# The third sign of an attention tile moved behind the next logits' second copy and the first turned block

## What was changed

In ScalarE's row, the second copy of the next tile's logits and the copy of the first turned block now stand ahead of the third sign. The other engines' rows, the work and the buffers are the same, in both passes.

```diff
@@ -1319,10 +1319,10 @@
                 sign(t - 1, 0)
                 take(t + 1, 0)
                 sign(t - 1, 1)
+                take(t + 1, 1)
+                take_turned(t - 1, 0)
                 sign(t - 1, 2)
                 sign(t - 1, 3)
-                take(t + 1, 1)
-                take_turned(t - 1, 0)
                 take_turned(t - 1, 1)
                 exponentials(t, 0)
                 exponentials(t, 1)
```

## The program it belongs to

```python
def _top_p_attention(X, W1, W2, W3):
    q = X @ W1.T @ W2.T
    k = X @ W3.T
    logits = q @ k.T / TAU
    probs = jax.nn.softmax(logits, axis=-1)
    idx = jnp.argsort(-probs, axis=-1)
    sp = jnp.take_along_axis(probs, idx, axis=-1)
    cs = jnp.cumsum(sp, axis=-1)
    keep_sorted = cs - sp < TOP_P
    rows = jnp.arange(probs.shape[0])[:, None]
    mask = jnp.zeros(probs.shape, dtype=bool).at[rows, idx].set(keep_sorted)
    A = probs * mask
    return A / jnp.maximum(A.sum(-1, keepdims=True), 1e-12)
...
for n in range(STEPS):
    A = _top_p_attention(Xa, W1, W2, W3)
    Xf = R @ Xf
    Xa = A @ Xa
    Z = Z + Xf @ U1[n].T + Xa @ U2[n].T
```

## Baseline

| | before |
|---|---|
| time, median of 3 runs | 3194.76 us (3190.47 to 3196.48) |
| the profiled execution's own time | 3193.93 us |
| its span | 3192.2 us |
| PE busy | 1819.1 us (57%) |
| DVE busy | 2207.2 us (69%) |
| ACT busy | 1312.1 us (41%) |
| POOL busy | 1307.7 us (41%) |
| L1283 ACT, copies of turned blocks | 300.7 us in 512, 602 ns each; idle before them 261.1 us, 260.8 of it until L1366 on PE |
| L1254 POOL, products with the mask | 599.3 us in 256, 2361 ns each; idle before them 591.2 us |
| L1366 PE, turning | 319.8 us in 2048; idle before them 80.5 us, 77.1 of it until L1254 on POOL |

### Its profile

How to read it: one execution, slowest core, us unless ns; L and a number is a source line. 1 busy time by engine, 2 the same in 40 slices (tenths; PEclk the granted TensorE clock), 3 DMA queues, 4 the chain that set the end, 5 groups by cost and what they waited for, 6 DMA issues and landing times. The chain is left out here.

```text
span 3192.2 us, 39726 instructions
## 1 busy us (share of the span) xinstructions
PE 1819.1 (57%) x12781; PEld 1510.0 (47%) x12781; DVE 2207.2 (69%) x5788; ACT 1312.1 (41%) x1934; POOL 1307.7 (41%) x817
## 2 busy tenths in 40 slices
PE   4787678888888689999999971222114010211100
PEld 4787446666666368878878860022114010211100
DVE  4888678878887288888888863788853434746533
ACT  2333268888887166676677640111002000100100
POOL 0000048766876146666665455011110227054273
PEclk9999889999998899999999985566557555555655
DMA  8999400000000132223322220000002111031110
GB/s 314 423 424 424 168 2 5 5 5 5 8 6 5 29 102 93 93 91 93 93 91 92 93 84 12 0 2 2 1 3 80 45 48 50 7 117 53 37 48 27
DMA packets 88727, 261.47 MB, mean 82 GB/s; under 512 B 21408, under 2 KB 48608, under 8 KB 75840
## 3 DMA queue, kind: packets, MB, share of 16 engines
q1 hardware_dynamic: 72640, 232.76, 20.3%
q0 software_dynamic: 15872, 26.12, 3.0%
HBM read 241.36 MB, written 17.47 MB: 81 GB/s over the span
## 5 line engine op out<-in xcount | busy, mean ns | idle before, releaser
L1254 POOL TENSOR_TENSOR l_prob<-l_prob,l_logit 128x1024 f32<-128x1024 f32 x256 | 599.3, 2361 | 591.2 <-ACT l_logit L1274 585.9
L1377 PE MATMUL l_acc_ps<-rows,l_turned 128*128 128x129 f32 x4096 | 572.7, 287 | 50.1 <-ACT l_turned L1283 50.0
L1377 PEld LDWEIGHTS l_acc_ps<-rows,l_turned 128*128 128x128 f32 x4096 | 527.2, 201 | 66.2 <-ACT l_turned L1283 66.2
L1430 DVE MAX8 l_cand<-l_logit 128x8 f32<-128x128 f32 x2048 | 402.3, 276 | 9.4 <-ACT l_logit L1266 4.0
L1283 ACT ACTIVATE l_turned<-l_turn_ps 128x512 f32<-128x512 f32 x512 | 300.7, 602 | 261.1 <-PE l_turn_ps L1366 260.8
L1366 PE MATMUL l_turn_ps<-unit_matrix,l_prob 128*128 128x128 f32 x2048 | 319.8, 286 | 80.5 <-POOL l_prob L1254 77.1
L1366 PEld LDWEIGHTS l_turn_ps<-unit_matrix,l_prob 128*128 128x128 f32 x2048 | 245.4, 147 | 156.8 <-POOL l_prob L1254 111.2
L167 PE MATMUL nb_r_ps<-rows,nb_adj_t 128*128 128x129 f32 x2048 | 254.2, 288 | 103.5 <-DMA nb_adj_t<-adj_tiles 103.5
L1293 ACT ACTIVATE l_prob<-l_logit,l_neg_top 128x1024 f32<-128x1024 f32 x256 | 292.9, 1149 | 19.0 <-DVE l_neg_top L1438 19.0
L167 PEld LDWEIGHTS nb_r_ps<-rows,nb_adj_t 128*128 128x128 f32 x2048 | 249.0, 203 | 108.5 <-issue 55.9
L1353 PE MATMUL l_logit_ps<-k_t,q_t 64*128 64x512 f32 x1024 | 275.0, 636 | 11.1 <-ACT l_logit L1266 8.1
(11 more groups left out here) (325 smaller groups left out, 3042.5 us busy)
## 6 DMA issues: line engine op xcount, KB each, us to landing
adj_rows<-adj SPq DMA_DIRECT2D x32, 2048.0 KB, 19.2
nb_adj_t<-adj_tiles SPq DMA_DIRECT2D x64, 1024.0 KB, 14.8
l_adj_t<-adj_tiles SPq DMA_DIRECT2D x128, 512.0 KB, 3.9
xa_dram<-l_out_tile SPq DMA_DIRECT2D x64, 64.0 KB, 3.7
kv_dram<-kv SPq DMA_DIRECT2D x1, 4096.0 KB, 12.4
hp_dram<-hp SPq DMA_DIRECT2D x1, 2112.0 KB, 9.6
o_number<-columns SPq DMA_DIRECT2D x1, 2048.0 KB, 10.8
pl_number<-columns SPq DMA_DIRECT2D x1, 2048.0 KB, 7.9
```

Of the source, the lines that this page charges most:

```text
L1254: nc.gpsimd.tensor_tensor(p[:, wide(c)], p[:, wide(c)], mask[:, wide(c)], ALU.mult).then_inc(kept_ready, 1)
L1377: last = nc.tensor.matmul(acc_ps[:, :], turned[g % 2][:, a * P:(a + 1) * P], rows[:, 4 * g + a, :], start=(g == 0 and a == 0), stop=(g == ...
L1430: V.max(cand[:, s * G8:(s + 1) * G8], logit[t % 3][:, s * SEG:(s + 1) * SEG])
```

## On the chip

Change in run time: -0.76%.

| | before | after |
|---|---|---|
| time, median | 3194.93 us (4 runs, 3190.47 to 3196.48) | 3170.34 us (4 runs, 3167.45 to 3171.93) |
| the profiled execution's span | 3192.2 us | 3169.6 us |
| first pass, first to last product copy (L1308) | 597.9 us | 585.5 us |
| second pass, the same | 732.8 us | 721.4 us |

The ratio is 0.9924 with a 95% interval of 0.9907 to 0.9941: faster, by 24.6 us. The spans of the two profiled executions differ by 22.6 us. The two passes became 23.8 us shorter, 12.4 us in the first and 11.4 us in the second, and the rest of the span 1.2 us longer. The lengths of the passes are read from the 64 copies of the product on ScalarE (L1308), one at the end of each tile.

What follows compares the result with a forecast made beforehand. A loop through ScalarE's fixed order and TensorE was taken to bound tiles of the two attention passes. Second pass -12 us and first +3 us sum to -9 us: 3186 us, range 3165 to 3203.

Steps and rivals of the forecast that it cites:

- The second pass, forecast at -12 us by 0.4 us a tile: Second pass: first products start about 0.65 us sooner, GpSimd's second product leaves about 0.4 us a tile; 31 x 0.4, about -12 us.
- Nothing lost on ScalarE in the second pass: Second pass: the moved sign costs ScalarE nothing, since it idled 0.39 us there; exponentials start at 1508.68 as before.
- The first pass at full clock, forecast 0.35 us a tile longer: First pass, full-clock tiles: ScalarE waits some 0.35 us for the first turned block in the row setting the tile; up to +11 us.
- The first pass as a whole, forecast at +3 us: First pass: longer full-clock tiles against gains in tiles with a lowered clock, taken together as +3 us.
- a tile that holds a stretch at half clock: First pass, tiles with granted clock at 0.83 and 0.75: ScalarE has slack, so earlier products gain 0.4 us.
- rarer stretches: First pass: shorter TensorE pauses may make the lowered-clock tiles, 20.0 us against 18.3, rarer; no size given.
- The forecast's strongest rival: Both passes: ScalarE's row longer in every first-pass tile, second gains nothing as GpSimd's third product starts late; 3206 us; slower 0.16.

## Afterwards

### Why the prediction was right in direction and range, and wrong about the first pass

The forecast was 9 us gained and 3186 us, and 3170.3 us came: 24.6 us gained, the right way and within the range of 3165 to 3203 us, but 16 us from the middle of it. Nearly all of that distance lies in the first pass.

The main cause of the measured 24.6 us: TensorE's first products of a tile start about 0.6 us sooner, since ScalarE no longer has the third sign ahead of the first turned copy (TensorE's idle time ahead of the products fell from 50.1 to 14.7 us over both passes). In the second pass that is 0.40 us of every tile. In the first it makes the stretches at half clock (3.4 us in which TensorE's granted clock is 0.50) fewer and cheaper, which outweighs a row of ScalarE that is in fact longer. A block below is 512 columns that TensorE turns and ScalarE copies.

- **The second pass, forecast at -12 us by 0.4 us a tile: the size was right, the limit that gave it was not.** Tiles went from 23.92 to 23.52 us, the pass from 732.8 to 721.4 us. With the new order in that pass alone the kernel took 3182.2 us, and the kernel before 3191.3 us in the same runs. The forecast let 0.4 us be left of 0.65 because the next turned block needs GpSimd's second product. That product ended 6.25 us into the tile and the block was turned from 6.33 us, 0.58 us sooner than before, so it took next to nothing away. The loss came behind it: the second turned copy, behind the moved sign, ended at 6.81 us, TensorE's second products started 0.49 us sooner and the logits after them 0.39 us sooner. That both limits come to 0.4 us is partly luck.
- **Nothing lost on ScalarE in the second pass: right.** Its new wait of 0.36 us for the block fell where it had waited 0.39 us for VectorE's maximum; the exponentials start at 6.70 us of the tile instead of 6.74.
- **The first pass at full clock, forecast 0.35 us a tile longer: right.** It measured 18.67 for 18.31 us. Here the exponentials never waited for the maximum, so ScalarE's 0.32 us for the block lengthens the row that sets the tile. With TensorE's pauses filled by extra turns the stretches at half clock went away in both orders, and the old order then took 568.2 us for the pass with 18.31 us a tile, the new one 578.9 us with 18.67: at full clock the change costs this pass about 10 us.
- **The first pass as a whole, forecast at +3 us: wrong, it measured -12.4 us.** The mis-sized term is the gain of a tile that holds a stretch at half clock. The forecast let such a tile gain 0.4 us and named rarer stretches without pricing them; its +3 us was also not added up from its tiles, since 19 tiles that gain 0.4 us and 9 that lose 0.35 us come to -4 us. Measured, a tile with a stretch took 19.88 us on average before and 19.08 us after, 0.8 us less. Over 28 tiles the kernel before took 542.4 us, which is 28 times 18.31 and 29.7 us more for its 19 stretches; the changed one took 528.8 us, which is 28 times 18.67 and 6.1 us more for its 15. So the longer row cost 10.1 us and the stretches gave back 23.6 us: 6 us because four are gone, 17 us because the rest cost 0.40 us each and not 1.57. The three tiles behind the 28 took 1.1 us more than before.
- **Why a stretch costs less now.** In the old order TensorE's chain and ScalarE's row were level there: with a stretch, ScalarE waited 1.44 us for the fourth turned block, and without one it did not wait. In the new order TensorE is early (products sooner) and ScalarE late (0.37 us), so TensorE has slack to lose; ScalarE waits only 0.30 us for the same block under a stretch of the same 3.4 us. The place of the stretch is not the reason: beginning 5.2 to 5.8 us into the tile, one costs 0.67 us in the new order and 1.46 to 1.65 us in the old. Of the 1.65 us of the later of these the new order takes off 0.62 us, because the products start that much sooner (5.13 us into the tile instead of 5.75), and 0.37 us because a tile at full clock is that much longer, which leaves the 0.67 us. With the turned copy alone moved ahead of the sign, TensorE's products start at the same 5.14 us but ScalarE is another 0.9 us later (exponentials at 7.40 us instead of 6.50), and there 14 stretches of the same length that began at 4.6 to 5.7 us cost nothing: their tiles took 19.57 to 19.59 us, as at full clock.
- **That the clock counts at all**, and is not a bystander of the earlier products, was shown in the old order itself: with six turns of the unit matrix in TensorE's longest pause, which ends on GpSimd either way, the first pass fell from 597.9 to 581.2 us, as 19 stretches in 28 tiles became 8; with three more turns in the second pause none was left in them, and it took 568.2 us.
- **The forecast's strongest rival was that ScalarE's row gets longer in every tile of the first pass and that the second gains nothing, since GpSimd's third product starts late, 3206 us: half of it was there.** ScalarE's row in the first pass did get longer. GpSimd's third product started up to 0.2 us late (in the second pass three products took 7.21 us instead of 7.03), but it ended 8.77 us into the tile and the block that needs it was turned 3.4 us later, at 12.2 us.
- **Both moved instructions are needed.** With the turned copy alone ahead of the sign ScalarE stood 1.24 us for the block and the kernel took 3218.1 us, for 3191.3 us of the kernel before in the same runs; with the copy of logits alone it took 3198.5 us, for 3197.6 us. The copy of logits gains nothing; it fills the time in which the block isn't ready.

The Trainium skill, "TensorE: Matmul & The Clock Gate", Part 1, has the clock throttled by default and released by activity, with 1.2 and 2.4 GHz as its two levels. The traces agree: in steps of 1 us the granted clock is 1.00 or 0.50 but for the edges, and filled pauses took the half away. The same page's section "Terms" puts the penalty at about the throttled time times (1 - K/N), K/N being the granted share of the clock, which at half clock and for a stretch of 3.4 us is an estimate of 1.7 us. The old order measured 1.46 to 1.66 us, the new one 0.26 to 0.68 us, and the turned copy moved alone nothing for 14 of its stretches, so the measurement decides, and all of these lie below the estimate.

### What to carry to other kernels

Within an engine's fixed row, place an instruction that others wait for at the moment at which its input is ready, and put work that nobody waits for ahead of it to fill the time; either half alone gained nothing here. Ask in each stage what ended the wait that the new order pushes against: the same 0.3 us of ScalarE was free in the pass in which it waited for VectorE anyway, and cost 0.37 us a tile in the pass in which it did not. Where tiles of one loop have two lengths, look at the granted clock tile by tile before pricing a change: the half-clock stretches were the larger term of the first pass, and nine turns of the unit matrix a tile in TensorE's pauses took 28 us off the kernel with ScalarE's row unchanged. Filled pauses in the old order for the first pass together with the new order in the second were not run.

### What the runs showed of the hardware that was not expected

- Six 128x128 turns of the unit matrix took 0.87 us in the pause and were enough to leave no stretch at half clock in 28 tiles of the new order, but 8 of 19 in the old one, with the same 1.12 us of pause left behind them. What differed was the next pause of TensorE, 0.25 us in the new order and 0.86 us in the old one; three more turns (0.49 us) there left 0.53 us of it and cleared the 8. The longest pause in such a tile of the unchanged kernel was 1.92 us.
- A stretch at half clock of the same 3.4 us cost a tile between nothing and 1.66 us. In the new order its cost rose with the place where it began, from 0.26 us at 4.2 us of the tile to 0.68 us at 5.7 us; in the old one from 1.46 us at 5.4 us to 1.66 us at 6.2 us. With the turned copy alone moved it went the other way: 0.2 to 0.3 us at 4.0 to 4.1 us, nothing from 4.6 us on.
